# A flow-attention stage in another order: the second batch's scores are copied by ScalarE and masked by GpSimd

## The diff under test

The norms are split: VectorE takes the statistics, GpSimd forms 1/std and -mean/std, and ScalarE applies them. The second batch's scores are copied out of PSUM by ScalarE and multiplied by the mask in SBUF by GpSimd; the first batch's masking moves to the start of VectorE's step. ScalarE also makes `q_odd` and the exp. The orders change: TensorE does both halves of scores(0) together, with cs_stage behind rT_stage and both ahead of the v matmuls, state_stage ahead of the second values, and the first head sums behind the output projection; VectorE does the x1 addition and its statistics ahead of the reciprocals, and `norm_in` at the start of the step. The core of the diff (the definitions of semaphores and buffers, the removed halves of moved lines and the constants are cut):

```diff
@@ TensorE
-                pe.wait_ge(S["st_kept"], 2 * t + b + 1)
+                if b == 0:
+                    pe.wait_ge(S["st_kept"], t + 1)
+                else:
+                    pe.wait_ge(S["st_kept1"], t + 1)
...
                     scores(0, 0)
+                    scores(0, 1)
+                if middle:
+                    pe.wait_ge(S["recip_n1"], v + 1)
+                if back:
+                    pe.wait_ge(S["fac_done"], u + 1)
+                    pe.wait_ge(S["qk_sig"], t if front else nt)
+                if middle or back:
+                    rT_stage()
+                if back:
+                    cs_stage(u)
                     pe.wait_ge(S["x1_done"], u)
...
-                    pe.wait_ge(S["st_kept"], 2 * u + 2)
+                    pe.wait_ge(S["st_copied"], u + 1)
                 if middle:
                     head_sums(v, 1, 0, "prod2", "sums2")
                 if back:
+                    state_stage(u)
                     values(u, 1)
-                    state_stage(u)
-                if front:
-                    head_sums(t, 0, 4, "prod1", "sums1")
...
                     wo_stage(u)
+                if front:
+                    head_sums(t, 0, 4, "prod1", "sums1")
@@ ScalarE
+            def apply_in(t):
+                act.wait_ge(S["off_in"], t + 1)
+                if t > 0:
+                    act.wait_ge(S["hT_ps"], t)
+                for b in range(B):
+                    a = nc.scalar.activation(hn[:, b], x[:, b, t, :], ACT.Identity, bias=off[:, 0, b:b + 1], scale=rstd[:, 0, b:b + 1])
+                a.then_inc(S["hn_in"], 1)
+            def apply_x1(u):
+                act.wait_ge(S["off_x1"], u + 1)
+                for b in range(B):
+                    a = nc.scalar.activation(x[:, b, u, :], x1[:, b], ACT.Identity, bias=off[:, 1, b:b + 1], scale=rstd[:, 1, b:b + 1])
+                a.then_inc(S["x_normed"], 1)
...
                     nc.scalar.copy(k_tok[:]..., psum[:, 7, :]).then_inc(S["kt_kept"], 1)
+                    if u >= 1:
+                        apply_x1(u - 1)
...
+                if back:
+                    act.wait_ge(S["st_ps"], 2 * u + 2)
+                    act.wait_ge(S["o_ps"], 2 * u)
+                    nc.scalar.copy(st[:, 1].rearrange("p r n -> p (r n)"), psum[:, 0:4, :].rearrange("p r n -> p (r n)")).then_inc(S["st_copied"], 1)
...
                     a.then_inc(S["qk_sig"], 1)
+                if t + 1 < nt:
+                    apply_in(t + 1)
...
+                    nc.scalar.activation(q_odd[:]..., qk[:, v % 2, 0:DC]..., ACT.Copy, scale=odd).then_inc(S["q_odd_done"], 1)
...
+                    act.wait_ge(S["cs_added"], v + 2)
+                    act.wait_ge(S["comp_done"], v)
+                    nc.scalar.activation(cs[:], cons[:, 1], ACT.Exp).then_inc(S["cs_done"], 1)
@@ VectorE
-            def mask_scores(u, b):
-                dve.wait_ge(S["st_ps"], 2 * u + b + 1)
+            def mask_scores(u):
+                dve.wait_ge(S["st_ps"], 2 * u + 1)
...
                 if back:
+                    mask_scores(u)
                     dve.wait_ge(S["cs_cum"], u + 1)
...
-                    mask_scores(u, 0)
+                if more:
+                    norm_in(t + 1)
...
-                if back:
-                    mask_scores(u, 1)
-                if more:
-                    norm_in(t + 1)
...
                     scans(t, 0, qk[:, t % 2], "cum1")
+                if back:
+                    keep_o(u, 1)
+                if front:
                     products(t, 0, qk[:, t % 2], "prod1")
...
+                if back:
+                    dve.wait_ge(S["wo_ps"], u + 1)
+                    dve.wait_ge(S["bo_added"], u + 1)
...
+                    dve.wait_ge(S["x_normed"], u)
+                    nc.vector.tensor_tensor(x1[:], psum[:, 6, :]..., x[:, :, u, :], ALU.add).then_inc(S["x1_done"], 1)
+                if back:
+                    norm_x1(u)
                 if front:
                     dve.wait_ge(S["sums1"], t + 1)
@@ GpSimd
                 nc.gpsimd.tensor_tensor(rstd[:, i], ve[:, i], mhalf[:], ALU.pow).then_inc(S["rstd_" + tag], 1)
+                pool.wait_ge(S["rstd_" + tag], t + 1)
+                nc.gpsimd.tensor_tensor(mr[:, i], mv[:, i, :, 0], rstd[:, i], ALU.mult).then_inc(S["mr_" + tag], 1)
+                pool.wait_ge(S["mr_" + tag], t + 1)
+                nc.gpsimd.tensor_tensor(off[:, i], zero[:], mr[:, i], ALU.subtract).then_inc(S["off_" + tag], 1)
...
                     rstd_("in", 0, t + 1)
+                if back:
+                    pool.wait_ge(S["st_copied"], u + 1)
+                    masked = st[:, 1].rearrange("p r (k i) -> p (r k) i", k=4)
+                    nc.gpsimd.tensor_tensor(masked, masked, tri.rearrange("p (o i) -> p o i", o=1).broadcast_to((P, 16, P)), ALU.mult).then_inc(S["st_kept1"], 1)
...
-                    nc.gpsimd.tensor_tensor(cs[:]..., euler[:], cons[:, 1]..., ALU.pow).then_inc(S["cs_done"], 1)
```

More of the change, by code:

```diff
@@ L187, in flow_block @@
         mhalf = sb("mhalf", [P, 2])
-        euler = sb("euler", [P, B * FH])
         stats = sb("stats", [P, 2, B, 6])
@@ L193, in flow_block @@
         rstd = sb("rstd", [P, 2, B])
+        mr = sb("mr", [P, 2, B])
+        off = sb("off", [P, 2, B])
+        zero = sb("zero", [P, B])
         hn = sb("hn", [P, B, D])
@@ L225, in flow_block @@
         x1 = sb("x1", [P, B, D])
-        names = """in_const in_raw w_high w_ready reset stats_in mv_in ve_in rstd_in hn_in hT_ps hT_high
+        names = """in_const in_raw w_high w_ready reset stats_in mv_in ve_in rstd_in mr_in off_in hn_in hT_ps hT_high
             hT_low qk_ps v_ps qk_sig v_kept cum1 carry1 prod1 sums1 recip1 recip_n1 rT_ps rT_kept
             spread_ps weighted cum2 carry2 prod2 sums2 cons_done alloc_done fac_done cs_done
-            cs_cum cs_added rcs_done comp_done vs_done rq_kept kt_ps kt_kept st_ps st_kept o_ps
+            cs_cum cs_added rcs_done comp_done vs_done rq_kept kt_ps kt_kept st_ps st_kept st_copied st_kept1 o_ps
             o_kept s_ps s_masked s_added qk_copied q_odd_done fac_ps fac_spread wo_ps bo_added x1_done
-            stats_x1 mv_x1 ve_x1 rstd_x1 x_normed""".split()
+            stats_x1 mv_x1 ve_x1 rstd_x1 mr_x1 off_x1 x_normed""".split()
         S = {n: sem(n) for n in names}
@@ L449, in step @@
                 if back:
-                    pe.wait_ge(S["st_kept"], 2 * u + 1)
+                    pe.wait_ge(S["st_kept"], u + 1)
                     scores(1, 0)
@@ L492, in _ @@
             act.wait_ge(S["in_const"], NCONST)
+            def apply_in(t):
[10 more added lines that the diff above has]
+                a.then_inc(S["x_normed"], 1)
+            apply_in(0)
             def step(t, front, middle, back):
@@ L530, in step @@
                     if back:
+                        act.wait_ge(S["st_ps"], 2 * u + 2)
+                    nc.scalar.activation(q_odd[:].rearrange("p c b n -> p (c b n)"), qk[:, v % 2, 0:DC].rearrange("p c b n -> p (c b n)"),
+                                         ACT.Copy, scale=odd).then_inc(S["q_odd_done"], 1)
+                    if back:
                         act.wait_ge(S["o_ps"], 2 * u + 2)
-                        act.wait_ge(S["q_odd_done"], v)
                     nc.scalar.copy(qk_back[:].rearrange("p g b n -> p (g b n)"), qk[:, v % 2].rearrange("p g b n -> p (g b n)")).then_inc(S["qk_copied"], 1)
+                    act.wait_ge(S["cs_added"], v + 2)
+                    act.wait_ge(S["comp_done"], v)
+                    nc.scalar.activation(cs[:], cons[:, 1], ACT.Exp).then_inc(S["cs_done"], 1)
             def with_weights(t, front, middle, back):
@@ L539, in _ @@
             run(with_weights)(act)
+            apply_x1(nt - 1)
         @block.vector
@@ L549, in norm_stats @@
                 nc.vector.bn_stats(stats[:, i, b], src).then_inc(S["stats_" + tag], 1)
-            def norm_in(t):
-                for b in range(B):
-                    plain(dve)
-                    dve.wait_ge(in_x[b], 16 * (t + 1))
-                    a = nc.vector.bn_stats(stats[:, 0, b], x[:, b, t, :])
-                a.then_inc(S["stats_in"], 1)
[L558 to L561, removed]
             def norm_rest(tag, i, t):
@@ L570, in norm_rest, with norm_in, norm_x1 @@
                 nc.vector.tensor_scalar(ve[:, i], mv[:, i, :, 1], LN_EPS, None, ALU.add).then_inc(S["ve_" + tag], 1)
-                dve.wait_ge(S["rstd_" + tag], t + 1)
+            def norm_in(t):
+                for b in range(B):
+                    plain(dve)
+                    dve.wait_ge(in_x[b], 16 * (t + 1))
+                    a = nc.vector.bn_stats(stats[:, 0, b], x[:, b, t, :])
+                a.then_inc(S["stats_in"], 1)
+                norm_rest("in", 0, t)
+            def norm_x1(u):
+                dve.wait_ge(S["x1_done"], u + 1)
+                for b in range(B):
+                    a = nc.vector.bn_stats(stats[:, 1, b], x1[:, b])
+                a.then_inc(S["stats_x1"], 1)
```

(28 more changed lines are left out.)

## What the kernel has to compute

```python
q = sigmoid(heads(x @ Wq + bq)); k = sigmoid(heads(x @ Wk + bk)); v = heads(x @ Wv + bv)
sink_incoming   = normal / einsum(q + EPS, cumsum(k) + EPS)
source_outgoing = normal / einsum(k + EPS, cumsum(q) + EPS)
conserved_sink   = einsum(q + EPS, cumsum(k * source_outgoing) + EPS) / normal
conserved_source = einsum(k + EPS, cumsum(q * sink_incoming) + EPS) / normal
sink_allocation = sigmoid(conserved_sink)
cs = exp(conserved_source)
source_competition = cs / cumsum(cs) * normal
out = causal_dot_product(q * (sink_incoming / normal), k, v * source_competition) * sink_allocation
return out @ Wo + bo
```

## Baseline

| what | before |
|---|---|
| median of 3 runs | 1940.42 us |
| profiled execution: time, span | 1950.59 us, 1948.8 us |
| busy over the span: PE, DVE, ACT, POOL | 92%, 73%, 45%, 29% |
| 118 to 405 us (287 us): PE, DVE, ACT, POOL busy | 255.47, 234.38, 48.60, 105.69 us |
| granted TensorE clock, 118 to 405 us | 0.84 |
| granted TensorE clock, 520 us to the end | 0.97 |

### One profiled run, no edit

One profiled execution on the slowest core, in us unless ns is written; L12 is line 12 of the kernel. 1 busy time (PEld: TensorE's weight loads), 2 busy tenths in 40 slices (PEclk: granted clock), 3 DMA queues, 4 the chain that ended last, 5 costly groups with the idle time before them and its releaser, 6 DMA issues.

```text
span 1948.8 us, 36607 instructions
## 1 busy us (share of the span) xinstructions
PE 1793.1 (92%) x13690; PEld 1522.3 (78%) x13690; DVE 1423.7 (73%) x3880; ACT 873.9 (45%) x1994; POOL 567.9 (29%) x463
## 2 busy tenths in 40 slices
PE   4889989988669999999999998999999999999996
PEld 3777777777558888888888887888888888888885
DVE  3687877877557777777777778777777777777772
ACT  1111111111135556556656555556556556556552
POOL 0234334334212232322232322222323322323321
PEclk8697887888678999999999999999999999999998
DMA  6000000000111000000000001110000000000000
GB/s 191 19 12 12 7 12 12 7 12 12 30 40 36 4 5 4 4 5 4 4 4 5 4 5 50 46 50 15 15 22 15 15 22 14 15 22 15 15 22 23
DMA packets 46191, 40.14 MB, mean 21 GB/s; under 512 B 11260, under 2 KB 44048, under 8 KB 46016
## 3 DMA queue, kind: packets, MB, share of 16 engines
q1 hardware_dynamic: 44928, 36.76, 6.2%
q10 hardware_dynamic: 1088, 1.05, 0.2%
HBM read 25.22 MB, written 8.39 MB: 17 GB/s over the span
## 4 chain that ended last, share of the span: by engine, by line
PE 57%; DVE 8%; issue 5%; ACT 1%; POOL 1%; DMA 0%; POOLq 0%; DVEq 0%; SPq 0%
PE psum L1154 12%; PE psum L1076 11%; PE psum L1164 9%; PE psum L1102 6%; PE psum L1130 6%; PE psum L1137 5%; PE psum L1109 3%; PE psum L1092 2%; PE psum L1116 2%; DVE t L1461 1%; DVE t L1462 1%; DVE kT L1490 1%; DVE r_wide L1525 1%; DVE hid L1568 1%; ACT gate L1371 1%
## 5 line engine op out<-in xcount | busy, mean ns | idle before, releaser
L1683 POOL TENSOR_TENSOR rn<-ss,mhalf 128x8 f32<-128x8 f32 x64 | 162.6, 2541 | 713.5 <-DVE ss L1475 713.5
L1343 ACT ACTIVATE probs<-probs,nmax,rn 128x256 f32<-128x256 f32 x512 | 300.3, 588 | 137.6 <-DVE nmax L1510 137.6
L1076 PE MATMUL psum<-wqkv,hT 128*128 128x512 f32 x1152 | 304.6, 410 | 4.8 <-DVE hT L1441 4.8
L1154 PE MATMUL psum<-h2T,w 128*128 128x256 f32 (+1 forms) x2112 | 284.8, 289 | 1.4 <-DVE h2T L1562 1.4
L1154 PEld LDWEIGHTS psum<-h2T,w 128*128 128x128 f32 (+1 forms) x2112 | 261.0, 188 | 8.6 <-issue 5.3
L1076 PEld LDWEIGHTS psum<-wqkv,hT 128*128 128x128 f32 x1152 | 211.0, 192 | 57.2 <-issue 10.4
L1502 DVE CUSTOM_DVE_ANT_0 probs<-psum,mask 128x256 f32<-128x256 f32 x512 | 195.6, 419 | 45.5 <-PE psum L1102 45.5
L1568 DVE SCALAR_TENSOR_TENSOR hid<-psum,b,gate 128x256 f32<-128x256 f32 x192 | 92.5, 482 | 167.7 <-ACT gate L1371 167.7
L1164 PE MATMUL psum<-w,hid 128*128 128x256 f32 (+1 forms) x768 | 194.1, 397 | 1.2 <-DVE hid L1568 1.2
L1164 PEld LDWEIGHTS psum<-w,hid 128*128 128x128 f32 (+1 forms) x768 | 136.2, 190 | 57.2 <-issue 42.1
L1371 ACT ACTIVATE gate<-psum,b 128x256 f32<-128x256 f32 x192 | 91.3, 475 | 197.7 <-PE psum L1154 188.2
(11 more groups left out here) (145 smaller groups left out, 3258.5 us busy)
## 6 DMA issues: line engine op xcount, KB each, us to landing
raw<-in_wqkv SPq DMA_DIRECT2D x3, 1536.0 KB, 7.5
x<-in_x SPq DMA_DIRECT2D x32, 128.0 KB, 2.1
tab<-in_tables SPq DMA_DIRECT2D x2, 2048.0 KB, 11.3
x_scratch<-f_x SPq DMA_DIRECT2D x16, 256.0 KB, 2.1
x1t<-x_scratch SPq DMA_DIRECT2D x16, 256.0 KB, 4.0
out<-x SPq DMA_DIRECT2D x16, 256.0 KB, 3.7
hs<-x SPq DMA_DIRECT2D x64, 63.5 KB
raw<-in_w SPq DMA_DIRECT2D x4, 640.0 KB, 5.4
```

What stands on the lines that cost most here:

```text
L1076: mm = nc.tensor.matmul(psum[:, bank, :], hT[:, b, a, c, 1 - c:1 - c + P], wqkv[:, m, c, j * INNER:(j + 1) * INNER], start=(n == 0), stop= ...
L1154: mm = nc.tensor.matmul(psum[0:n, UP_BANK[r], g * 256:(g + 1) * 256], w1[:, m, c, f0:f0 + n], h2T[:, a, c, :], start=(k == 0), stop=(k == 5))
L1343: a = nc.scalar.activation(one, one, ACT.Exp, bias=nmax[:, h:h + 1], scale=rn[:, b, h:h + 1], accum_out=psm[:, h:h + 1])
L1683: nc.gpsimd.tensor_tensor(rn[:, b, HEADS:2 * HEADS], ss[:, b, HEADS:2 * HEADS], mhalf[:, 0:HEADS], ALU.pow).then_inc(rnorm_k, 1)
```

## Forecast, written ahead of the run

VectorE and TensorE taking turns were said to hold each flow step; of 5.6 us taken off VectorE, about 3.8 would show in each of 16 steps, about 60 us, giving 1880 us, range 1852 to 1908.

## On the chip

The kernel now needs 2.3% less time.

The changed kernel took 1895.64 us (median of four runs, 1893.40 to 1898.31) against 1939.64 us: ratio 0.9772, 95% interval 0.9748 to 0.9796, or 44 us less. All of it lies in the flow stage: from the last update of the state to the end the profiles show 1423.4 us before (525.4 to 1948.8) and 1422.4 us after (469.2 to 1891.6). The profiled runs themselves took 1950.59 and 1893.40 us, so passes read from the profile before are a little longer than those of the median run: by 11 us over 16 passes, about 0.7 us each, as an estimate.

The account below looks back on a forecast made before the run.

Parts of the forecast that it names:

- The failed step: Flow stage: one masking and both norms' applications and waits leave VectorE, 5.6 us a step; 3.5 to 4 show, about 60 us.
- GpSimd's masking: Flow stage, second batch's scores: masking 2048 elements on GpSimd should take about 5.1 us a step.
- its way to the slow side: Flow stage: GpSimd's masking, delayed sigmoids and table loads form a longer chain; 1 us more a step, about 1957 us; slower 0.04.
- The table loads: ScalarE in the flow stage: Exp beside Sigmoid may load tables twice a step; no separate size given.
- The waits for GpSimd's 1/std: VectorE's two norms in each flow step: waits ahead of the applications, 2 x 0.82 us, counted within the 5.6 us.
- TensorE's wait for the masking: Flow step: TensorE idles about 2 us for VectorE's late masking of the second batch's scores, before the second weighted products.
- The next limit: Behind the scores: ScalarE's copy and GpSimd's masking, 7.4 us together, should limit the step next, with TensorE's own work.
- The layers untouched: Layers behind the flow stage: the change acts in the flow stage alone and leaves them as they were.

## Afterwards

### Why the time was right and the reason was not

The predicted 1880 us, 1852 to 1908, held the 1895.6 us measured, but the sum behind it failed. That the number fits is luck: a gain from another source had about the predicted size.

**Main cause.** The new orders of TensorE's and VectorE's work, with the exp on ScalarE, made the gain, and it shows as TensorE running at its full clock for more of the time. With the masking of batch 1 and both norms put back on VectorE, in the new orders, the kernel took 1896.8 us, the same ratio to before (0.9772) as with the whole change. In the profiled executions the fifteen passes between the first and the last update of the state took 427.4 us before and 385.7 in the changed kernel, some 42 us less; another 14.5 us lie ahead of the first update, and the profiled execution before was 11 us slower than the median. Of the 42 us, 37 are TensorE's busy time, 370.2 against 333.4 us with nearly the same number of matmuls (3554 and 3569), at a mean clock of 0.82 and 0.90; only 5 are its idle time.

In the kernel before no pass has a mean clock above 0.88. With the new orders alone five passes have 1.00, and two passes of that kernel show the clock's price with nothing else changed (length, then PE, PEld, DVE, ACT, POOL busy, clock, DMA share, GB/s):

```profile
187.38:215.40 28.02, 24.46 (x249) 21.77 (x248) 23.01 (x52) 8.16 (x15) 6.15 (x10) 0.88 0.03 11
320.73:345.53 24.80, 21.24 (x249) 18.71 (x248) 23.02 (x52) 8.15 (x15) 6.15 (x10) 1.00 0.04 12
```

Which edit of the orders keeps the clock up, and how, is not shown. The order at the end of the pass is the one piece that was put back by itself, in the kernel without the two moves: the ratio then rose to 0.9877, some 20 us, and the clock over the passes fell from 0.89 to 0.81. A part of this may belong to the second norm, which that kernel applies in another place and 0.74 us more slowly. In the new order the output projection runs ahead of the head sums of the first products, while VectorE does the products, the conserved sums and the new state; then the head sums run while VectorE does the x1 addition and its statistics. From 160 to 400 us VectorE waited 10.7 us for those head sums and 8.4 us for the projection in the kernel before, and 0 and 1.6 us in the new orders; but there it waited 16.3 us for the values instead, so these waits alone do not account for the gain. A similar piece (0.9976 to 0.9877) lies in the head of the pass with exp on ScalarE; the two were not told apart, and no run moved the exp alone. In the old orders the exp on GpSimd had ended 2.0 us before TensorE began the sums that need it (336.24 and 338.23 us), so it did not hold them up there. The old orders with the norms applied later and q_odd on ScalarE gave no more than the last 5 us (0.9976, 0.9952 to 0.9999). A common pass of the kernel before, and an undisturbed one of the whole change, beside that of 24.80 us with the orders alone:

```profile
363.85:391.50 27.65, 24.75 (x248) 21.60 (x248) 23.87 (x54) 4.86 (x10) 10.65 (x9) 0.88 0.03 11
```

```profile
263.18:287.44 24.26, 21.23 (x247) 18.59 (x246) 21.13 (x47) 11.97 (x20) 10.57 (x11) 0.99 0.04 12
```

VectorE's idle time fell from 3.78 us before to 1.78 with the orders alone, and its work by 0.85 us. But TensorE's idle time did not fall (2.90, then 3.56, and 3.03 us with the whole change): the pass became shorter by its busy time, 24.75 against 21.24 us. The moves then took 1.9 us more of VectorE's work and brought 1.35 us of its idle time back.

**The failed step: 5.6 us a pass off VectorE's path, of which 3.8 would show, 60 us in all.** That work left VectorE, but its absence bought about half a microsecond in an undisturbed pass (24.80 to 24.26 us) and nothing in the measured times. Two things ate it. The prediction named both and gave neither a term of its own; it only let 5.6 shrink to 3.8:

- GpSimd's masking (4.53 us; 5.1 was estimated) stalls VectorE's scans in SBUF: one scan in a pass took up to 1986 ns against 453, until the masking ended. With the masking cut to 8 of 128 columns the kernel took 1859.5 us, 36 less. The prediction used this only as its way to the slow side. The Trainium skill, "SBUF — State Buffer", section "Who interferes with whom", says that a VectorE instruction with two SBUF inputs contends with a GpSimd instruction that reads SBUF, and that the later one is blocked until the earlier ends; this trace agrees.
- The table loads came, 1.28 us twice a pass, one of them ahead of the sigmoids that the scans wait for. With Sigmoid in place of Exp the kernel took 1882.0 us, 13.6 less.

**The waits for GpSimd's 1/std, 2 x 0.82 us, in the same sum.** With these alone taken out of the old kernel it took 1938.5 us, ratio 0.9977: they were slack, as VectorE then waited 11.6 us more for TensorE from 160 to 400 us, where 14.0 us of waits for GpSimd had gone.

**What the prediction left out: the orders, and TensorE's clock.** It read the change as offloads and counted nothing for the order of TensorE's and VectorE's work, which is where the gain is. Its sum had no term for the clock either, although in the pass from 203.54 to 231.19 us, which it looked at, TensorE had half its clock for some 7 us.

**TensorE's wait for the masking, about 2 us a pass, named as what holds the step.** Its direct price was small (a pass of 24.15 us with the wait, at full clock, against 24.3 in the changed kernel without it), its price in clock was not. With the masking alone back on VectorE the kernel took 1915.9 us: TensorE was idle 1.83 us, and in most passes then worked about 6 us at half clock. With that gap filled by products that nobody reads it took 1892.3 us, at a clock of 0.94 over the passes in place of 0.85. So the masking's move is worth some 20 us (1915.9 to 1895.6), by the clock, where the norms are on ScalarE. Where they are on VectorE too, the same gap of 1.86 us is there, yet 1896.8 us were measured; why the clock falls in most passes of the one and fewer of the other stays open.

**The next limit was to be copy and masking, 7.4 us behind the scores.** They took 6.5 us (275.42 to 281.89), and the values that need them waited 0.2 us. The chain ran through the stalled scans and oT instead, for which TensorE waited 2.5 us.

**The layers untouched.** Right: 1423.4 and 1422.4 us from the last update of the state to the end.

### What to carry to other kernels

When a change mixes new orders with moved work, undo the moves and keep the orders before crediting the offload. Work moved off a busy engine pays only if that engine's next wait does not take its place: look at what it would wait for next, and what the receiving engine will do beside it in SBUF. A short idle gap of TensorE may cost more through the clock than through its length, so read the granted clock of each pass before comparing passes: here 37 of 42 us were TensorE's busy time and not its waits.

### What the runs showed of the hardware

- A GpSimd operation on SBUF can hold VectorE up until it ends: an application of a norm that started 0.54 us into a masking of 4.53 us took up to 4159 ns instead of 406, and the kernel with the norms back on VectorE and the masking on GpSimd became slower than the one before (1958.6 us). A VectorE operation with an operand in PSUM went on beside the masking at its usual length (oT, 0.42 us).
- A change of ScalarE's table took 1.28 us and no more here: the load began 0.02 us after the copy's end and the sigmoids followed it at once (277.31 + 1.28 = 278.59; they began at 278.60). The Trainium skill, "ScalarE: Activation LUTs", section "What ACT_TABLE_LOAD costs", gives the same 1283 ns but adds about 1380 ns of drain to each switch; this trace shows no such time, so the measurement decides.
- TensorE, granted 2.4 GHz, came back from a gap of about 1.8 us at 1.2 GHz in some passes and at 2.4 in others of the same kernel: with the new orders alone a pass of 28.02 us (gap 1.84, clock 0.88) and one of 24.80 (gap 1.86, clock 1.00).
